# Four blocks on one core: landmark attention on two lanes while the other blocks run on two

**Trace summary.** One profiled execution on the slowest core, in us unless ns is written; L12 is line 12 of the kernel. 1 busy time (PEld: TensorE's weight loads), 2 busy tenths in 40 slices (PEclk: granted clock), 3 DMA queues, 4 the chain that ended last, 5 costly groups with the idle time before them and its releaser, 6 DMA issues.

```text
span 3506.0 us, 58694 instructions
## 1 busy us (share of the span) xinstructions
PE 2876.1 (82%) x21827; PEld 2249.4 (64%) x21827; DVE 2199.3 (63%) x7008; ACT 1789.0 (51%) x4471; POOL 1317.6 (38%) x1400
## 2 busy tenths in 40 slices
PE   4779999999999999956878957788768778587886
PEld 2358888888888888844656545575446565365654
DVE  4346666666666666646656775567766567755676
ACT  4644544544454445434555645655546556356564
POOL 2434433433343343428261044721182520547110
PEclk9579999999999999977988868998879898798997
DMA  1000000000000000020000000000000000000000
GB/s 28 1 1 1 2 1 1 1 2 1 1 1 2 1 1 1 1 69 1 1 1 1 1 13 1 1 1 1 7 7 1 1 1 1 12 1 1 1 1 7
DMA packets 18909, 15.83 MB, mean 5 GB/s; under 512 B 2880, under 2 KB 17344, under 8 KB 18624
## 3 DMA queue, kind: packets, MB, share of 16 engines
q1 hardware_dynamic: 18624, 12.07, 1.2%
HBM read 9.97 MB, written 2.10 MB: 3 GB/s over the span
## 4 chain that ended last, share of the span: by engine, by line
PE 23%; POOL 11%; DVE 10%; ACT 9%; DMA 1%; issue 1%; SPq 0%; POOLq 0%; DVEq 0%
ACT work L910 4%; PE psum L1162 3%; POOL work L996 3%; PE psum L857 3%; POOL work L1000 3%; DVE work L784 3%; ACT work L1196 2%; PE psum L1154 2%; PE psum L1170 2%; POOL work L989 2%; POOL work L990 2%; PE psum L859 1%; PE psum L812 1%; PE psum L1043 1%; PE psum L848 1%
## 5 line engine op out<-in xcount | busy, mean ns | idle before, releaser
L626 POOL TENSOR_TENSOR a_turn<-a_turn,a_raw 128x544 f32<-128x544 f32 (+1 forms) x384 | 441.8, 1161 | 806.1 <-DVE a_raw L559 806.0
L410 PE MATMUL psum<-a_state 128*128 128x136 f32 x3072 | 414.3, 287 | 0.5 <-DVE a_state L565 0.5
L415 PE MATMUL psum<-a_raw 128*128 128x136 f32 x3072 | 406.1, 283 | 5.8 <-DVE a_raw L559 5.8
L410 PEld LDWEIGHTS psum<-a_state 128*128 128x128 f32 x3072 | 381.9, 194 | 29.8 <-issue 28.8
L415 PEld LDWEIGHTS psum<-a_raw 128*128 128x128 f32 x3072 | 374.3, 191 | 39.4 <-issue 28.2
L498 ACT ACTIVATE a_turn<-a_state 128x544 f32<-128x544 f32 (+1 forms) x320 | 182.0, 580 | 353.2 <-DVE a_state L565 351.7
L559 DVE SCALAR_TENSOR_TENSOR a_raw<-a_state,psum 128x544 f32<-128x544 f32 x384 | 275.1, 719 | 113.9 <-PE psum L410 109.8
L728 POOL TENSOR_TENSOR small<-small,minus_half 128x2 f32<-128x2 f32 x144 | 99.7, 694 | 641.7 <-DVE small L722 640.8
L565 DVE SCALAR_TENSOR_TENSOR a_state<-psum,a_turn 128x544 f32<-128x544 f32 x320 | 229.9, 722 | 115.9 <-PE psum L415 68.2
L1196 ACT ACTIVATE work<-work,small 128x128 f32<-128x128 f32 (+1 forms) x512 | 190.7, 445 | 174.4 <-DVE small L1227 174.4
L910 ACT ACTIVATE work<-work,small 128x128 f32<-128x128 f32 (+1 forms) x512 | 218.2, 510 | 106.2 <-DVE small L958 106.2
(11 more groups left out here) (244 smaller groups left out, 6712.3 us busy)
## 6 DMA issues: line engine op xcount, KB each, us to landing
stream<-in_x SPq DMA_DIRECT2D x4, 512.0 KB, 6.2
x<-in_x SPq DMA_DIRECT2D x16, 128.0 KB, 2.2
out<-x SPq DMA_DIRECT2D x16, 128.0 KB, 1.8
b_wqkv<-in_b_wqkv SPq DMA_DIRECT2D x2, 768.0 KB, 5.4
f_w<-in_f_w SPq DMA_DIRECT2D x2, 341.0 KB, 6.1
b_rope<-in_b_rope SPq DMA_DIRECT2D x2, 256.0 KB, 4.3
b_wo<-in_b_wo SPq DMA_DIRECT2D x2, 256.0 KB, 5.9
d_w<-in_d_w SPq DMA_DIRECT2D x2, 256.0 KB, 2.8
```

The lines of the kernel that those rows point to most:

```text
L410: mm = pe.matmul(out_of(j), st[:, j, 0:P], st[:, j, :], start=True, stop=True)
L415: mm = pe.matmul(out_of(j), diff[:, j, 0:P], diff[:, j, :], start=True, stop=True)
L626: pool.tensor_tensor(lin[:, :, columns], part[:, :, columns], diff[:, :, columns], ALU.subtract).then_inc(*did("pool.lin"))
```

**Timings so far.**

| | before |
|---|---|
| median of 3 runs | 3525.76 us |
| profiled execution, time / span | 3507.38 / 3506.0 us |
| TensorE busy | 2876.1 us (82%) |
| VectorE busy | 2199.3 us (63%) |
| ScalarE busy | 1789.0 us (51%) |
| GpSimd busy | 1317.6 us (38%) |
| mean granted TensorE clock | 0.891 |

**Reference program.**

```python
def _iterative_inv(mat, n_iter=6):
    I = jnp.eye(mat.shape[-1], dtype=mat.dtype)
    K = mat
    V = K.swapaxes(-1, -2) / jnp.max(jnp.sum(K, axis=-2))
    for _ in range(n_iter):
        KV = jnp.matmul(K, V)
        V = jnp.matmul(0.25 * V, 13.0 * I - jnp.matmul(KV, 15.0 * I - jnp.matmul(KV, 7.0 * I - KV)))
    return V
...
    kernel_1 = jax.nn.softmax(jnp.einsum('bhld,bhmd->bhlm', Q, K_lm), axis=-1)
    kernel_2 = jax.nn.softmax(jnp.einsum('bhmd,bhnd->bhmn', Q_lm, K_lm), axis=-1)
    kernel_3 = jax.nn.softmax(jnp.einsum('bhmd,bhld->bhml', Q_lm, K), axis=-1)
    X = jnp.matmul(jnp.matmul(kernel_1, _iterative_inv(kernel_2)), jnp.matmul(kernel_3, V))
...
x = x + _layernorm(_L0_attn_ref(_layernorm(x)))   # 16 heads of 8, 128 landmarks
x = x + _layernorm(_L0_ffn_ref(_layernorm(x)))    # two layers: local attention (8 heads of 64), gated forward
x = x + _layernorm(_L1_attn_ref(_layernorm(x)))   # causal attention with a linear bias, 16 heads
x = x + _layernorm(_L1_ffn_ref(_layernorm(x)))    # 8 experts, the best 2
```

**Patch.** The landmark stage runs on lanes 0 and 2, eight sequences each. Lanes 1 and 3 run the later blocks, seven sequences each, on what the landmark lanes have finished; a lane whose sequence is not yet done only yields. Lanes 0 and 2 take one last sequence of the later blocks each. The barrier between the two stages is gone, and all buffers exist at the same time: those of the landmark stage lie in `work`, `q_turn` and `k_turn` of the same lane. `kern2` is stored to DRAM in its own stage and loaded again, a quad at a time, into two buffers per lane. In an iteration the linear part `lin` is one VectorE step right after `diff`; before, ScalarE scaled the state (`part`) and GpSimd subtracted `diff`.

```diff
+A_LANES, B_LANES = (0, 2), (1, 3)
...
+        a_of = {lane: list(range(n, n_seq, len(A_LANES))) for n, lane in enumerate(A_LANES)}
+        late = min(len(A_LANES), n_seq)
+        b_of = {lane: list(range(n, n_seq - late, len(B_LANES))) for n, lane in enumerate(B_LANES)}
+        for n, lane in enumerate(A_LANES[:late]):
+            b_of[lane] = [n_seq - late + n]
...
+        kern2_dram = nc.dram_tensor("kern2", [n_seq, P, HEADS_A, P], F32, kind="Internal").ap()
...
+        whole = [w[:, :, :].rearrange("p n c -> p (n c)") for w in work]
+        raw = [w[:, 0:8 * P].rearrange("p (r m) -> p r m", r=8) for w in whole]
+        turn = [w[:, 8 * P:8 * P + 8 * MW] for w in whole]
+        state = [w[:, 8 * P + 8 * MW:8 * P + 12 * MW].rearrange("p (j c) -> p j c", j=4) for w in whole]
...
+                    if stored[lane].count:
+                        pool.wait_ge(*stored[lane].all())
                     for h in range(2):
                         pool.wait_ge(*at(f"dve.inv{h}"))
-                            pool.tensor_tensor(kern2[:, h0:h0 + 4, :], exps[h], ...
+                        pool.tensor_tensor(kern_buf[lane][h], exps[h], ...
+                    sp.wait_ge(*at("pool.kern1"))
+                    sp.dma_start(kern2_dram[b, :, 4 * g:4 * g + 8, :], k_turn[lane] ...).then_inc(*stored[lane].one())
...
+        def load_kern2(lane, b, g):
+            a, first = g % 2, 2 * (g // 2)
+            heads = kern2_dram[b, :, 8 * a:8 * a + 8, :].rearrange("p (k j) m -> p k j m", k=2)
+            sp.dma_start(kern_buf[lane][g % 2].rearrange("p (k j) m -> p k j m", k=2),
+                         heads[:, :, first:first + 2, :]).then_inc(*kern_in[lane][g % 2].one())
...
 # pe_nystrom
+                    pe.wait_ge(*kern_in[lane][g % 2].all())
                     for j in range(4):
                         mm = pe.transpose(b1[:, j * P:(j + 1) * P], kern(j), ident[:, :])
...
+                    after = (b, g + 2) if g < QUADS - 2 else (a_of[lane][n + 1], g + 2 - QUADS) if b != a_of[lane][-1] else None
+                    if after:
+                        sp.wait_ge(*at("pe.row"))
+                        load_kern2(lane, *after)
...
 # act_nystrom
-                        act.activation(part, st[:, :, :], ACT.Copy, scale=3.375 * SIGMA / 2.75).then_inc(*did("act.part"))
...
 # pool_nystrom
-                            pool.tensor_tensor(lin[:, :, columns], part[:, :, columns], diff[:, :, columns], ALU.subtract).then_inc(*did("pool.lin"))
...
 # dve_nystrom
                         dve.scalar_tensor_tensor(out=pairs_of(diff), in0=pairs_of(st[:, :, :]), scalar=-3.5 * s, in1=two[:, :, 0:2 * MW],
                                                  op0=ALU.mult, op1=ALU.add).then_inc(*did("dve.diff"))
+                        columns = slice(0, MW) if k < ITERS - 1 else slice(P, MW)
+                        dve.wait_ge(*at("dve.diff"))
+                        dve.scalar_tensor_tensor(out=lin[:, :, columns], in0=st[:, :, columns], scalar=3.375 * SIGMA / 2.75,
+                                                 in1=diff[:, :, columns], op0=ALU.mult, op1=ALU.subtract).then_inc(*did("dve.lin"))
                         yield
                         dve.wait_ge(*at("pe.square"))
-                            dve.wait_ge(*at("pool.lin"))
+                        dve.wait_ge(*at("dve.lin"))
...
+                    if g == QUADS - 1:
+                        a_done[b] = at("dve.written")
...
 # pe_sequences, and likewise the other engines
-            for b in range(lane, n_seq, LANES):
+            for b in b_of[lane]:
+                while b not in a_done:
+                    yield
...
+        def pe_lane(lane):
+            if lane in a_of:
+                yield from pe_nystrom(lane)
+            yield from pe_sequences(lane)
...
-        interleave([(pe_sequences(n), dve_sequences(n), act_sequences(n), pool_sequences(n)) for n in range(min(LANES, n_seq))], 3)
+        interleave([(pe_lane(n), dve_lane(n), act_lane(n), pool_lane(n)) for n in range(LANES)], (0, 0, 12, 0))
```

More of the change, by code:

```diff
@@ L71, in all, with interleave @@
         return self.sem, self.count
[L74 to L76 removed]
+def interleave(programs, starts):
+    left = [list(entry) for entry in zip(programs, starts)]
     while left:
@@ L107, in bass_four_blocks @@
         pick = sb(top, "pick", [P, 8])
+        a_of = {lane: list(range(n, n_seq, len(A_LANES))) for n, lane in enumerate(A_LANES)}
[3 more added lines that the diff above has]
+            b_of[lane] = [n_seq - late + n]
+        x_buf = [sb(top, f"x{n}", [P, TPS, P]) for n in range(LANES)]
+        feats = [sb(top, f"feat{n}", [P, SEQ]) for n in range(LANES)]
+        work = [sb(top, f"work{n}", [P, 3, TPS * INNER]) for n in range(LANES)]
+        q_turn = [sb(top, f"q_turn{n}", [P, HEADS_B // 2, SEQ]) for n in range(LANES)]
+        k_turn = [sb(top, f"k_turn{n}", [P, HEADS_B // 2, SEQ]) for n in range(LANES)]
+        values = [sb(top, f"values{n}", [P, TPS, HEADS_B, HD_B + 1]) for n in range(LANES)]
+        c_values = [sb(top, f"c_values{n}", [P, TPS, HEADS_A, HD_A + 1]) for n in range(LANES)]
+        small = [sb(top, f"small{n}", [P, 160]) for n in range(LANES)]
+        kern2_dram = nc.dram_tensor("kern2", [n_seq, P, HEADS_A, P], F32, kind="Internal").ap()
         x_dram = io["x"].rearrange("b (i p) d -> p (b i) d", p=P)
@@ new lines, in bass_four_blocks @@
+        feat = [t[:, 4 * P:4 * P + SEQ] for t in turn]
+        q_t, k_all = [t[:, 0, :] for t in q_turn], [t[:, 1, :] for t in q_turn]
+        q_lm, k_lm = [t[:, 2, 0:P] for t in q_turn], [t[:, 2, P:SEQ] for t in q_turn]
+        kern_buf = [[t[:, 2 * n:2 * n + 2, :].rearrange("p c t -> p (c t)").rearrange("p (j m) -> p j m", j=4) for n in range(2)]
+                    for t in k_turn]
+        v_ext = c_values
+        w_ext = [sb(top, f"a_w{n}", [P, 4, HD_A + 1]) for n in range(LANES)]
+        few = [t[:, 7, 0:4 * HD_A].rearrange("p (j d) -> p j d", j=4) for t in raw]
@@ new lines, in bass_four_blocks @@
+        stats, moments, deviation, rstd = (raw[n].rearrange("p r m -> p (r m)")[:, 0:n_tiles * w].rearrange(
+            "p (t s) -> p t s", s=w) for n, w in enumerate((6, 2, 1, 1)))
+        root_scale = 1.0 / math.sqrt(math.sqrt(HD_A))
+        ident_load, a_load = Loads(nc, top, "load_ident"), Loads(nc, top, "load_a")
+        sp.dma_start(ident[:, :], io["ident"]).then_inc(*ident_load.one())
+        x_load = []
+        for g in range(0, n_tiles, TG):
+            x_load.append(Loads(nc, top, f"load_x{g}"))
+            sp.dma_start(stream[:, g:g + TG, :], x_dram[:, g:g + TG, :]).then_inc(*x_load[-1].one())
@@ L675, in bass_four_blocks @@
         cd_load = Loads(nc, top, "load_cd")
-        for n in range(min(LANES, n_seq)):
-            sp.dma_start(x_buf[n][:, :, :], x_dram[:, TPS * n:TPS * n + TPS, :]).then_inc(*x_in[n].one())
+        for lane, b in ((lane, b_of[lane][0]) for lane in range(LANES) if b_of[lane]):
+            sp.dma_start(x_buf[lane][:, :, :], x_dram[:, TPS * b:TPS * b + TPS, :]).then_inc(*x_in[lane].one())
         sp.dma_start(band[:, :], io["b_band"]).then_inc(*b_load[0].one())
@@ new lines, in bass_four_blocks @@
+        dve.memset(eps[:, :], LN_EPS).then_inc(*norm_step())
+        for k, g in enumerate(range(0, n_tiles, TG)):
+            tiles, group = range(g, g + TG), slice(g, g + TG)
+            dve.wait_ge(*x_load[k].all())
+            for t in tiles:
+                mark = dve.bn_stats(stats[:, t, :], stream[:, t, :])
+            mark.then_inc(*norm_step())
+            dve.wait_ge(norm_dve, n_norm[0])
+            for t in tiles:
+                mark = dve.bn_aggr(moments[:, t, :], stats[:, t, :])
+            mark.then_inc(*norm_step())
+            act.wait_ge(norm_dve, n_norm[0])
+            act.activation(deviation[:, group, 0], moments[:, group, 1], ACT.Sqrt, bias=eps[:, 0:1]).then_inc(norm_act, 1)
+            dve.wait_ge(norm_act, k + 1)
+            dve.reciprocal(rstd[:, group, 0], deviation[:, group, 0]).then_inc(*norm_step())
+            dve.wait_ge(norm_dve, n_norm[0])
+            for t in tiles:
+                mark = dve.tensor_scalar(stream[:, t, :], stream[:, t, :], moments[:, t, 0:1], rstd[:, t, :],
+                                         ALU.subtract, ALU.mult)
+            mark.then_inc(*norm_step())
@@ new lines, in bass_four_blocks @@
+        dve.wait_ge(*a_load.all())
+        dve.tensor_scalar(bq[:, :], bq[:, :], root_scale, None, ALU.mult)
+        dve.tensor_scalar(bk[:, :], bk[:, :], root_scale, None, ALU.mult).then_inc(*norm_step())
+        pe.wait_ge(*ident_load.all())
+        pe.wait_ge(norm_dve, n_norm[0])
+        act.wait_ge(norm_dve, n_norm[0])
+        act.preload_act_table_set(LOG_AND_EXP)
+        pool.wait_ge(*a_load.all())
+        pool.wait_ge(norm_dve, n_norm[0])
+        one = Signals(nc, top, "kern2")
@@ new lines, in bass_four_blocks, with pe_kern2 @@
+        stored = [Loads(nc, top, f"store_kern2_lane{n}") for n in range(LANES)]
+        colmax_done = []
```

(248 more changed lines are left out.)

738 lines of the change are left out of this document (230 added, 508 removed).

**Estimate beforehand.** The prediction took mixed rounds, mostly TensorE work with in-order waits remaining, to decide the time: 835 us for the start and unmixed rounds plus 687 mixed rounds of 3.6 us (2473 us) gave about 3310 us, range 3130 to 3540.

**Effect.** The kernel now needs 3.1% more time.

The changed kernel takes 3635.27 us (median of four runs, 3627.57 to 3640.97) where the kernel before takes 3524.68 us: a ratio of 1.0313, 95% interval 1.0293 to 1.0334. It is 3.1% slower; 3310 us was predicted.

The account below looks back on a forecast made before the run.

Parts of the forecast that it names:

- The count of rounds: Whole kernel: some 912 rounds in place of 855; about 105 with two landmark lanes only, 687 mixed, 60 and 50 later-block.
- The 2.3 us a round: Opening stretch with two landmark lanes only: estimated length of each of about 105 rounds.
- 414 us were forecast: End of the kernel: 60 rounds with four later-block lanes at 4.4 us, then 50 with two at an estimated 3.0 us.
- an estimated 3.0 us a round: Last 50 rounds, with two later-block lanes only: the length assumed for each.
- 180 us: Time ahead of the landmark stage, added to the rounds in the forecast sum.
- I take m = 3.6 us, TensorE at 89%: Rounds with two landmark and two later-block lanes: m is one such round's length, 687 of them making 2473 us.
- 3.2 us of TensorE work: Mixed round: TensorE's share, forecast as 2 x 0.77 + 2 x 0.85 us.
- 2.85 us on VectorE: Mixed round: VectorE's share, 2.5 us plus 0.35 us for the linear step, said to fit with little room.
- The stated way to a slower time: Mixed rounds at 4.1 us, with new VectorE work on the path and later-block waits holding landmark matmuls: 3650 us.
- The chance of 0.22 for slower: Whole kernel: chance given to a slower time, beside 0.75 for faster and 0.03 for within 0.2%.

**Why the prediction was wrong.**

The main cause of the slower time is the lane split. With the split undone alone, and kernel 2 in DRAM, the shared buffers and the VectorE step all kept, the kernel took 3429 us; with it, 3635 us, beside 3525 us before any change. By the pages of these two kernels, 115 us of the 206 are more TensorE work (2979.5 us busy, from 2864.3) and 90 us more TensorE idle time (654.9 us, from 564.7).

- **The count of rounds was nearly right.** Some 912 rounds were forecast, but those that were added up (105 with two landmark lanes alone, 687 mixed, 60 and 50 at the end) are 902; the trace has 704 mixed ones. The stretch with two landmark lanes alone took 228 us for 99 rounds. The 2.3 us a round that were estimated for it came out, though no row stood behind them. The stretch after the last landmark step took 392 us, where 414 us were forecast, in part from an estimated 3.0 us a round without a row. The time ahead of the landmark stage was read as 180 us; it is 205 us, as it was before.

- **The step that failed is the length of a mixed round, "I take m = 3.6 us, TensorE at 89%".** It measured 3.99 us, TensorE at 85%. The 3.6 us were 3.2 us of TensorE work and 0.4 us of idle time; the trace has 3.38 and 0.62 us (2377 and 435 us over 704 rounds), so both terms were too small. The longer round makes 275 us over 704 rounds, the 17 rounds more than forecast make 61 us and the time ahead 25 us; the stretch with two landmark lanes and the end took 36 us less. Together this is the error of 325 us. The prediction saw that the busy times of two landmark and two later steps fit in a round (2.85 us on VectorE), and took it that landmark matmuls would fill the waits of the later blocks. They did not. In the kernel without the split a landmark round takes 3.27 us (1294 us for 396 rounds, TensorE busy for 3.17 us of one) and a later one about 4.3 us (1930 us for some 450, thinly filled ones at the ends included; busy for 3.30 us), so the mean is 3.8 us. The mixed round lies 0.2 us above it: 0.14 us of TensorE work and 0.08 us of idle time.

- **The waits of both kinds stayed.** TensorE's idle time in a mixed round is 435 us / 704 = 0.62 us. Before, it was 4.5% of a 3.24 us round and 23% of a 4.4 us round, which for half of each is 0.58 us: the waits of both kinds simply add. Added over the groups of landmark matmuls, idle time goes from 42 us without the split to 203 us with it, while ahead of the later blocks' matmuls it falls only from 436 to 365 us.

The timeline of the changed kernel shows one such wait (start, duration, engine, line, idle before it):

```profile
1016.54 1.19 PE L495 MATMUL psum<-work 128*128 128x136 f32 x8
1017.26 1.27 DVE L950 TENSOR_REDUCE small<-work 128x8 f32<-128x512 f32 x2
1017.57 0.38 PE L537 MATMUL psum<-ident,work 128*128 128x128 f32 x2
1018.56 0.17 DVE L954 TENSOR_SCALAR small<-small 128x16 f32<-128x16 f32 x1
1018.65 0.72 DVE L646 SCALAR_TENSOR_TENSOR work<-psum,work 128x544 f32<-128x544 f32 x1
1019.42 1.19 PE L490 MATMUL psum<-work 128*128 128x136 f32 x8 [1.47 <-DVE work L646]
```

The matmuls of a landmark step (L495) end at 1017.7 us. The VectorE step that they feed, L646, stands behind two reductions and a clip of a later block and begins at 1018.65 us; TensorE, whose next steps stand behind that, idles for 1.47 us. With four landmark lanes the steps between are other lanes' matmuls and 0.7 us steps of the same kind, and TensorE waits 11 us for VectorE over the whole iteration work.

- **The added work is matmuls at half the clock.** The landmark iteration's 6144 matmuls take 301 ns in place of 285, 951 us in place of 828 us. Sorted by the trace's clock records, the 5484 that ran wholly at 2.4 GHz took 285 ns on average, as in the kernel without the split, and the 558 wholly at 1.2 GHz took 442 ns. In the mixed stretch TensorE stood at the lower level 74 times, for 444 of 2808 us; in the landmark stretch without the split twice, for 17 of 1294 us. The later blocks' matmuls, whose stretch rose from a mean clock of 0.84 to 0.92, keep their sum (1642 and 1648 us, the thin end at 0.76 among it).

One fall, in the kernel after (stretch, length, busy us of PE, PEld, DVE, ACT, POOL, then clock, DMA share, GB/s), and two groups of eight landmark matmuls in it:

```profile
644.00:646.00 2.00, 1.90 (x17) 1.48 (x16) 2.00 (x2) 0.00 (x0) 2.00 (x2) 1.00 0.00 0
646.00:650.00 4.00, 0.85 (x19) 0.64 (x20) 3.93 (x13) 0.92 (x3) 3.39 (x4) 1.00 0.00 0
650.00:654.00 4.00, 2.37 (x13) 1.81 (x12) 2.05 (x4) 2.61 (x6) 2.00 (x2) 0.54 0.01 4
654.00:658.00 4.00, 4.00 (x24) 4.00 (x24) 1.95 (x5) 0.60 (x1) 0.20 (x1) 0.61 0.00 0
658.00:662.00 4.00, 4.00 (x27) 3.12 (x26) 1.11 (x6) 1.27 (x2) 0.61 (x1) 1.00 0.00 0
...
644.71 1.19 PE L495 MATMUL psum<-work 128*128 128x136 f32 x8
...
653.51 2.02 PE L490 MATMUL psum<-work 128*128 128x136 f32 x8
```

TensorE is busy for 0.85 of 4 us, its clock falls, eight matmuls then take 2.02 us in place of 1.19, and the clock is back after it was busy throughout. The Trainium skill, page "TensorE: Matmul & The Clock Gate", section "Part 1: The HAM clock gate", says that the gate gives half or full rate by how busy the engine has been recently; these rows agree. The share of a whole stretch does not tell the level: from 244 to 428 us, with two landmark lanes alone, TensorE was busy 81% of the time and stayed at 1.00, while the mixed stretch, 85% busy, has 0.92. (The trace has no clock record ahead of 244 us; eight landmark matmuls took 2.15 to 2.18 us there, as at the lower level, so the 1.00 of the first window holds from 244 us on.) What the slower matmuls add to the waits of other engines was not isolated.

- **The stated way to a slower time came close in its number, with half of its reason.** It gave 4.1 us a round and 3650 us, with the linear step's VectorE time on the path and each wait of a later block holding the landmark matmuls behind it. The second half is what the trace shows. The first is not: with the linear part put back on ScalarE and GpSimd, and the split kept, the kernel took 3669 us, 34 us more than with it on VectorE, and with it on VectorE but no split it was faster than before. That 3650 us lies near 3635 us is luck in part. The chance of 0.22 for slower was too low for a sum that broke even at a mixed round of 3.9 us, 0.1 us above the mean of the two old rounds.

- **Alignment and order change little, as far as they were tried.** One lane 13 rounds late in place of 12 made 3686 us; both landmark lanes ahead of the later ones in each round made 3600 us, with 195 us of idle time ahead of the landmark matmuls in place of 203.

- **The cost goes with the number of mixed rounds.** With 402 of them in place of 704 the kernel took 3537 us: 108 us over the 3429 us without any, where the whole split costs 206 us. As an estimate, 704 rounds that each lie 0.21 us above the mean of the two pure ones make 148 us of the 206. The thinly filled stretches carry much of the rest: 228 us for 186 landmark steps by two lanes (one of them starts 12 rounds late), where four lanes need 47 rounds or 152 us.

- **What the rest of the change brought, by the traces.** Without the split the landmark rounds keep their length (3.27 us; 1342 us for 414 rounds, or 3.24, before), and the later stage its own (1930 and 1934 us, with the lanes six and three rounds apart), but the first later block starts at 1500 us in place of 1573 us: there is no barrier, so one lane's later blocks start while the others finish. This is read from the traces; no run put the barrier back.

**What to carry to other kernels.**

Busy times that fit side by side in a round are no evidence that a mixture runs at their sum: in this kernel, where all engines take the lanes' steps in one fixed order, two kinds of lanes kept the waits of both. Before pairing a stage that keeps TensorE at 96% with one that leaves it at 77%, compute the break-even against the plain mean of the two, and ask what the dense stage stands to lose, in waits and in clock: here the clock took more than the waits above that mean. With all four lanes alike and no barrier between the stages, the same kernel was 2.9% faster than before; the split cost 6.2%.

**What the runs showed of the hardware.**

The linear step reads both inputs from SBUF. With GpSimd busy for 6% of the landmark stretch (78 of 1294 us, no split) and for 26% of the mixed one (726 of 2812 us, split) its full form differs, while the steps of the same shape with one input in PSUM hardly do (717 and 718 ns, 716 and 722 ns). From VectorE's groups by form, without the split:

```profile
L637 DVE SCALAR_TENSOR_TENSOR work<-work 128x544 f32<-128x544 f32 x320 | 232.0, 725 | 11.0
```

and with it:

```profile
L640 DVE SCALAR_TENSOR_TENSOR work<-work 128x544 f32<-128x544 f32 x320 | 255.8, 799 | 11.0
...
643.89 2.97 POOL L1013 TENSOR_TENSOR work<-work,b_rope 128x512 f32<-128x512 f32 x2
643.95 1.78 DVE L640 SCALAR_TENSOR_TENSOR work<-work 128x544 f32<-128x544 f32 x1
```

Of the 320 steps with the split, the 224 that no GpSimd instruction overlaps in the trace took 725 ns, none over 727; the 96 that one overlaps took 974 ns on average and up to 1810. The step beside it with one input in PSUM, L636, took 716 ns where GpSimd overlaps it and 719 ns where not. The Trainium skill, page "SBUF — State Buffer", section "Who interferes with whom", says that VectorE and GpSimd take turns at a shared pair of SBUF ports; the 725 and 974 ns agree with it. It is 24 us of VectorE time in all; what it adds to the waits of TensorE was not isolated.
